# A decoder layer in one kernel: batch 1's shift rows stacked from the bound, cross output copies on ScalarE, norms reordered

## The chip, the cores and the metric

The kernel runs on 1 core of one Trainium2 chip. The metric is the device time of one execution in microseconds (us). A core has TensorE (PE in the profile; PEld are its weight loads), VectorE (DVE), ScalarE (ACT), GpSimd (POOL) and SyncE (SP), which issues nearly all transfers here. Each engine takes its own instructions in the order in which they are written; engines meet at semaphores.

## The reference

One decoder layer on 4 batches of 256 tokens of 128 features. Every sub-layer adds its input and is normed after that (mean and variance over the features). Cut to what matters:

```
# 1 self attention in chunks of 128 tokens, 16 heads of 8
s_intra = q k^T / sqrt(8) per chunk;   intra = softmax(s_intra) v
inter   = softmax over the means of k of this and earlier chunks, times the means of v
x1 = norm(x + (intra + inter) wo + bo)
# 2 cross attention on a context of 1601 tokens, 16 heads of 8
q = x1 Wq + bq; k = ctx Wk + bk; v = ctx Wv + bv
x2 = norm(x1 + softmax(q k^T / sqrt(8)) v Wo + bo)
# 3 experts: the best 2 of 8, weighted by the softmax of their two gate values, and a shared one
swiglu(h) = (h w1) * sigmoid(h w1) * (h w2) @ w3
x3 = norm(x2 + sum of gate * swiglu_e(x2) + swiglu_shared(x2))
```

## The kernel before, in words

**Three stages, one TensorE queue.** Self attention runs in 8 ticks of two units each (a unit is a batch and 4 of its 16 heads); `SELF_JOBS` says which other jobs stand at the end of each tick. Cross attention runs in 208 steps: 4 batches, 4 groups of 4 heads, 13 tiles of 128 context rows. A step is four score matmuls (L671), one exponent of 1024 columns on ScalarE (L920) and four value matmuls (L684). `CROSS_JOBS` says at which step each other job stands: projections of the remaining context (`keys`, `values`), queries, output projections, gates, and the expert matmuls of the batches already through (`hidden`, `expert_out`, from step 72 on). Behind step 208 the rest of the experts runs alone; this is the tail.

**A turn of four steps** of cross attention is issued on TensorE as scores of m and m + 1, values of the four steps before, scores of m + 2 and m + 3, then the jobs of the four steps. Where a group of heads ends inside these values, the jobs of m and m + 1 come between its last values and the first of the next group, which wait until the output bank is copied:

```
values_of([v for v in behind if v // KT == first_group])
if rest:
    jobs_of(m, m + 1); values_of(rest); scores_of(m + 2, m + 3); jobs_of(m + 2, m + 3)
else:
    scores_of(m + 2, m + 3); jobs_of(m, m + 1, m + 2, m + 3)
```

The copy of this bank (L1090, `copy_cross_o`) stands in VectorE's queue ahead of the jobs of step m. ScalarE takes exponents m, m + 1, m + 2, m + 3 and then its share of the jobs of the four steps.

**Ring.** Jobs write to three PSUM banks in turn (`PLACE`); a job waits until the job three places earlier is copied out.

**Keys.** Each of 16 chunks of keys (four to a batch) is split into three bf16 parts (VectorE L1037 to L1047, the last part on GpSimd, L1327; for chunks 0 to 3 ScalarE makes the first copies), stored to DRAM (`store_keys`) and loaded again in groups of heads (`load_group`) to one of three slots. The key range (`key_bounds`, L1149 and L1151) is the largest absolute value of a batch's keys; with the queries it gives the `bound` of the scores (L624), whose negative is the softmax shift. The shift is split in three as well, and `stack_shifts` puts it in three rows of the query operand `qst` by three transfers of 8 KB (L391). `gap` judges whether the bounds are too loose: batch 0 by itself, batches 1 to 3 together; only then `exact2` computes exact maxima (a branch that this input does not take). `shift_split` counts the judgements.

**SyncE's order** around the change: keys 8 to 11, group 4, keys 12 to 15, group 5, `exact_keys(1)`, `stack_shifts(1)`, the nine expert weights (L451), group 6, then queries and shifts of batch 2, and so on.

**Norms** (`norm`, L1109 to L1129 on VectorE): statistics and a seed of 1 / sqrt on VectorE; three Newton steps and the subtraction either on VectorE ("here") or on GpSimd (L309 to L317, L1361). Here are the norm of batch 0 after self attention, the one of batch 3 after cross attention, and the last one.

## Time and profile before

| | us |
|---|---|
| median of 3 runs (lowest to highest) | 455.71 (452.44 to 457.84) |
| the profiled execution | 457.26 |
| its span, first to last instruction | 455.5 |
| busy in the span: PE / PEld | 395.2 / 271.6 |
| busy in the span: ACT / DVE / POOL | 260.5 / 199.3 / 89.8 |

The span is nearly the whole time of an execution. Busy times of different engines overlap. A row of the timeline shows the start of a piece of work, its length, the engine and line, what it writes and reads, how many instructions are merged, and in brackets how long the engine had been idle and who released it. The granted clock is TensorE's, in tenths of full speed (2.4 GHz); 5 is its lower level (1.2 GHz).

### The profile page before, as it was taken

To read this page: it belongs to the slowest core of one execution; us is meant where nothing else is said; L and a number is where in the kernel's file an instruction comes from. 1 tells how busy PE (TensorE), PEld (TensorE's weight loads), DVE (VectorE), ACT (ScalarE), POOL (GpSimd) and SP (SyncE) were. 2 spreads that over 40 slices of the span, in tenths; PEclk is the share of its full clock that TensorE was granted. 3 is DMA by queue.
4 is the path that set the end of the run, shared out by engine and by line. 5 is a ranking of instruction groups with operands and counts; after the bars stand their busy time and mean duration, and the time that the engine had idled before them with its cause. 6 is when DMAs were issued, how large, how long until landed. Compare 5 with 4: busy or idle time off the path is not lost.

```text
span 455.5 us, 9993 instructions
## 1 busy us (share of the span) xinstructions
PE 395.2 (87%) x3950; PEld 271.6 (60%) x3950; DVE 199.3 (44%) x571; ACT 260.5 (57%) x319; POOL 89.8 (20%) x200
## 2 busy tenths in 40 slices
PE   5798687896898749789999999999899999969893
PEld 2686565563564415456667766667675666757792
DVE  2678565466777101123223334223233412275775
ACT  3775243655675627767777767767677676602220
POOL 8839333530222000300000023000021120000300
PEclk9999799998999859989999999999999999988998
DMA  8111743667653695524134552232414000000000
GB/s 252 70 55 55 109 102 63 143 154 128 154 91 106 84 273 103 100 57 78 33 51 63 78 77 37 50 57 42 68 26 69 1 13 1 1 1 2 12 1 12
DMA packets 22712, 32.76 MB, mean 72 GB/s; under 512 B 2712, under 2 KB 15960, under 8 KB 22616
## 3 DMA queue, kind: packets, MB, share of 16 engines
q1 hardware_dynamic: 22256, 31.91, 34.9%
q8 instruction: 32, 0.52, 0.5%
q10 hardware_dynamic: 408, 0.20, 0.2%
q14 instruction: 16, 0.13, 0.1%
HBM read 23.58 MB, written 5.44 MB: 64 GB/s over the span
## 4 chain that ended last, share of the span: by engine, by line
PE 73%; DVE 8%; issue 8%; ACT 6%; DMA 3%; SPq 1%; DVEq 0%; ACTq 0%
PE ps L684 21%; PE ps L671 18%; PE ps L713 12%; PE ps L724 6%; ACT probs L920 4%; PE ps L567 3%; DMA qst<-shp 2%; PE ps L515 2%; PE ps L507 2%; PE ps L471 1%; PE ps L579 1%; PE ps L588 1%; DMA xsT<-in_xT 1%; DVE mid L1254 1%; ACT mid L886 1%
## 5 line engine op out<-in xcount | busy, mean ns | idle before, releaser
L920 ACT ACTIVATE probs<-ps 128x1024 f32<-128x1024 f32 (+1 forms) x208 | 201.1, 1024 | 102.1 <-PE ps L671 102.0
L671 PE MATMUL ps<-qst,kst 96*128 96x256 bf16 (+1 forms) x832 | 114.3, 279 | 14.3 <-ACT probs L920 7.5
L684 PE MATMUL ps<-probs,vst 128*9 128x256 f32 (+1 forms) x1664 | 106.8, 392 | 5.6 <-DVE osb L1090 4.1
L671 PEld LDWEIGHTS ps<-qst,kst 96*128 96x128 bf16 (+1 forms) x832 | 76.8, 100 | 56.3 <-ACT probs L920 25.9
L713 PE MATMUL ps<-xsT,late 128*128 128x256 f32 x288 | 74.6, 391 | 6.3 <-DVE mid L1260 3.6
L684 PEld LDWEIGHTS ps<-probs,vst 128*9 128x9 f32 (+1 forms) x1664 | 40.3, 92 | 54.1 <-issue 17.3
L713 PEld LDWEIGHTS ps<-xsT,late 128*128 128x128 f32 x288 | 51.5, 195 | 15.1 <-DVE mid L1260 3.8
L309 POOL TENSOR_TENSOR root<-rstd 128x2 f32<-128x2 f32 x27 | 5.3, 196 | 269.2 <-DVE rstd L1120 259.2
L1254 DVE SCALAR_TENSOR_TENSOR mid<-mid,ps 128x512 f32<-128x512 f32 x36 | 24.7, 687 | 76.0 <-ACT mid L886 76.0
L886 ACT ACTIVATE mid<-ps 128x512 f32<-128x512 f32 x36 | 21.6, 600 | 38.5 <-PE ps L713 38.5
L724 PE MATMUL ps<-late,mid 128*128 128x128 f32 x288 | 39.8, 281 | 1.8 <-DVE mid L1260 1.3
L724 PEld LDWEIGHTS ps<-late,mid 128*128 128x128 f32 x288 | 37.5, 195 | 5.5 <-DVE mid L1260 2.1
L1260 DVE SCALAR_TENSOR_TENSOR mid<-mid,ps 128x512 f32<-128x512 f32 x36 | 24.8, 688 | 32.3 <-PE ps L713 29.8
L1276 DVE SCALAR_TENSOR_TENSOR xs<-ps,gw,xs 128x128 f32<-128x128 f32 x64 | 19.5, 346 | 25.9 <-PE ps L724 25.7
L1327 POOL TENSOR_TENSOR late<-late 128x400 bf16<-128x400 f32 (+1 forms) x16 | 15.1, 944 | 56.0 <-DVE late L1047 56.0
L837 ACT ACTIVATE probs<-ps 128x1024 f32<-128x1024 f32 x16 | 15.6, 1023 | 11.1 <-PE ps L567 11.1
L1090 DVE COPY osb<-ps 128x256 f32<-128x256 f32 x16 | 6.8, 423 | 32.8 <-PE ps L684 32.7
L567 PE MATMUL ps<-kst 64*128 64x128 f32 x256 | 17.7, 292 | 2.6 <-DVEq L1012 2.6
L1319 POOL TENSOR_SCALAR kst<-probs,cst 128x256 f32<-128x256 f32 x32 | 19.6, 627 | 1.2 <-ACT probs L788 1.1
L567 PEld LDWEIGHTS ps<-kst 64*128 64x128 f32 x256 | 16.2, 202 | 5.2 <-POOL kst L1319 2.9
L588 PE MATMUL ps<-cst,osb 128*128 128x128 f32 x64 | 9.3, 293 | 7.5 <-issue 5.9
L1361 POOL TENSOR_SCALAR xs<-xs,mv,rstd 128x128 f32<-128x128 f32 x18 | 14.8, 830 | 1.0
(155 smaller groups left out, 326.3 us busy)
## 6 DMA issues: line engine op xcount, KB each, us to landing
kst<-key_parts SPq DMA_DIRECT2D x144, 100.1 KB
key_parts<-late SPq DMA_DIRECT2D x12, 300.0 KB, 4.3
late<-in_w_moe SPq DMA_DIRECT2D x9, 384.0 KB, 11.2
late<-in_ctxT SPq DMA_DIRECT2D x4, 800.5 KB, 12.0
qst<-qparts SPq DMA_DIRECT2D x33, 64.0 KB
key_parts<-late SPq DMA_DIRECT2D x4, 300.8 KB, 7.6
kst<-kst SPq DMA_DIRECT2D x2, 300.4 KB
xsT<-in_xT SPq DMA_DIRECT2D x1, 512.0 KB, 3.9
```

The source lines that it names most:

```text
L567: last = pe.matmul(ps[:, 2 * (u % 2) + t, at:at + 128], km[64 * t:64 * t + 64, b % 2, 2 * g + a, c * 128:(c + 1) * 128], qm[64 * t:64 * t ...
L671: last = pe.matmul(ps[0:LK[k], 2 * (m % 2) + j // 2, (j % 2) * S:(j % 2 + 1) * S], kst[0:ROWS, s, j, 128 * k:128 * k + LK[k]], qst[0:ROWS, ...
L684: last = pe.matmul(ps[32 * j:32 * j + VW, O_BANK, 0:S], vst[0:LK[k], b, k, HG * g + j, :], probs[0:LK[k], m % NP, j * S:(j + 1) * S], star ...
L713: last = pe.matmul(ps[:, bank(name), f * S:(f + 1) * S], moe_w[:, e, a * F + f * 128:a * F + (f + 1) * 128], xsT[:, b * S:(b + 1) * S], st ...
L724: last = pe.matmul(ps[:, bank(name), piece * D:(piece + 1) * D], hidden[:, k % 2, f * S + piece * 128:f * S + (piece + 1) * 128], moe_w[:, ...
L837: sc.activation(probs[:, u % 4, :], ps[:, 2 * (u % 2):2 * (u % 2) + 2, :].rearrange("p b n -> p (b n)"), ACT.Exp, scale=SCALE).then_inc(s1 ...
L886: sc.activation(gated[:, k % 2, :], ps[:, bank(("hidden", b, i, 0)), :], ACT.Tanh, scale=0.5).then_inc(tanh_done, 1)
L920: sc.activation(probs[0:LK[k], m % NP, :], ps[0:LK[k], 2 * (m % 2):2 * (m % 2) + 2, :].rearrange("p b n -> p (b n)"), ACT.Exp, scale=SCALE ...
L1254: ve.scalar_tensor_tensor(gated[:, k % 2, :], gated[:, k % 2, :], 1.0, ps[:, src, :], ALU.add, ALU.mult).then_inc(free, 1)
L1260: ve.scalar_tensor_tensor(hidden[:, k % 2, :], gated[:, k % 2, :], 0.5, ps[:, src, :], ALU.mult, ALU.mult).then_inc(free, 1)
L1276: last = ve.scalar_tensor_tensor(xs[:, t, :], ps[:, src, p * D:(p + 1) * D], gw[:, t, EXPERTS[i]:EXPERTS[i] + 1], xs[:, t, :], ALU.mult, A ...
L1319: last = po.tensor_scalar(km[:, b % 2, i, :], kf1[:, b * S:(b + 1) * S], blocks[:, i:i + 1], minus[:, i:i + 1], ALU.mult, ALU.add)
```

## The change

It moves jobs, hands work to other engines and reorders SyncE's queue; what is computed is the same.

1. `stack_shifts(1)` waits for the split bound of batch 1 (`bound_split`) and no longer for the judgement of batches 1 to 3; it stands right behind `stack_queries(1)`. If the judgement asks for exact shifts, `exact_keys(1)` stacks them again, as it does for batch 0.
2. Cross output copies go from VectorE to ScalarE, behind the exponents of m and m + 1, with a semaphore of their own (`o2_copied`).
3. `norm1`, the norm of batch 0 after self attention, becomes a job of tick 4, so that VectorE's copy of tick 3's output comes before it. The norm of batch 3 after cross attention goes to GpSimd like the others.
4. `key_bounds` runs at the end of the fourth key chunk of a batch.
5. Key chunks 4 to 6 and value chunks 4 and 5 go to ticks 4 to 8 of self attention; ScalarE copies out chunks 4 and 5 too. All later chunks, queries, bounds and the judgement come 2 to 6 steps earlier.
6. Gates of batches 0 to 2 come one step later; expert weights are loaded 3 before and 6 behind key group 6; `load_ctx(3)` and some stores come earlier.

```diff
-    4: [("turn_o", 1, 1), ("turn_x", 0), ("queries", 0)],
-    5: [("turn_n", 1, 1), ("bound", 0), ("out", 1, 1), ("gap", 0)],
-    6: [("turn_o", 1, 2)],
-    7: [("turn_n", 1, 2), ("out", 1, 2)],
-    8: [("exact2", 0), ("turn_o", 1, 3)],
+    4: [("norm1",), ("keys", 4), ("turn_o", 1, 1), ("turn_x", 0)],
+    5: [("queries", 0), ("turn_n", 1, 1), ("values", 4), ("bound", 0), ("out", 1, 1)],
+    6: [("gap", 0), ("keys", 5), ("turn_o", 1, 2)],
+    7: [("turn_n", 1, 2), ("values", 5), ("out", 1, 2)],
+    8: [("exact2", 0), ("keys", 6), ("turn_o", 1, 3)],
 }
+ON_SCALAR = 6
...
-    for n in range(4, 4 * B):
-        add((7 * n - 26) // 2, "keys", n)
-        add((7 * n - 22) // 2, "values", n)
+    for n in range(6, 4 * B):
+        if n > 6:
+            add((7 * n - 37) // 2, "keys", n)
+        add((7 * n - 33) // 2, "values", n)
     for b in range(1, B):
-        add(5 + 9 * b, "turn_x", b)
-        add(7 + 9 * b, "queries", b)
-        add(6 + 12 * b, "bound", b)
-    add(44, "gap", 1)
-    add(47, "exact2", 1)
+        add(3 + 9 * b, "turn_x", b)
+        add(5 + 9 * b, "queries", b)
+        add(9 + 9 * b, "bound", b)
+    add(40, "gap", 1)
+    add(43, "exact2", 1)
...
-        add(at + (25 if late else 19), "gate", b)
-        add(at + (29 if late else 22), "gate_exp", b)
+        add(at + (25 if late else 20), "gate", b)
+        add(at + (29 if late else 23), "gate_exp", b)
...
             def stack_shifts(b):
-                if b:
+                if b >= 2:
                     sp.wait_ge(shift_split, 2)
                 sp.wait_ge(q_rows, 1)
                 for i in range(PARTS):
-                    if b == 0:
-                        sp.wait_ge(bound_split, i + 1)
+                    if b < 2:
+                        sp.wait_ge(bound_split, 3 * b + i + 1)
...
             stack_shifts(0)
+            store_keys(4)
+            store_keys(5)
             exact_keys(0)
             sp.wait_ge(shift_split, 1)
             copy_ones(1)
             load_group(1)
-            store_keys(4)
+            store_keys(6)
             copy_ones(2)
             load_group(2)
-            for n in range(5, 8):
-                store_keys(n)
+            store_keys(7)
+            load_ctx(3)
+            store_keys(8)
             load_group(3)
-            load_ctx(3)
             stack_queries(1)
-            for n in range(8, 12):
+            stack_shifts(1)
+            for n in range(9, 13):
                 store_keys(n)
             load_group(4)
-            for n in range(12, 16):
+            for n in range(13, 16):
                 store_keys(n)
             load_group(5)
             exact_keys(1)
-            stack_shifts(1)
...
-            for i, e in enumerate(EXPERTS):
-                sp.dma_start(moe_w[:, e, :], w_moe[e]).then_inc(moe_loaded[i // 3], 16)
             for q in range(6, U):
+                if q < 8:
+                    for i in range((0, 3)[q - 6], (3, E + 1)[q - 6]):
+                        sp.dma_start(moe_w[:, EXPERTS[i], :], w_moe[EXPERTS[i]]).then_inc(moe_loaded[i // 3], 16)
...
+            def copy_cross_o(q):
+                b, g = divmod(q, G)
+                sc.wait_ge(av_done, KT * (q + 1))
+                if g == 0:
+                    until_filled(sc, (*before("turn_o", 2, b), 1))
+                if q == 0:
+                    sc.wait_ge(o_copied, TICKS)
+                sc.activation(osb[:, b % 2, g, :], ps[:, O_BANK, 0:S], ACT.Copy).then_inc(o2_copied, 1)
+
             for m in range(0, LAST, 4):
                 for pair in (m, m + 2):
                     for step in (pair, pair + 1):
                         if step < ALL:
                             cross_exp(step)
+                    for q in range(U):
+                        if pair == copy_slot(q):
+                            copy_cross_o(q)
...
                 ve.tensor_copy(parts[:, 1, :], rest).then_inc(k_part2, 1)
+                if c == 3:
+                    key_bounds(b)
...
-                    norm(CHUNKS * b, CHUNKS, 1, b == B - 1)
-                else:
+                    norm(CHUNKS * b, CHUNKS, 1, False)
+                elif b:
                     until_copied(ve, ("out", 1, b))
-                    norm(CHUNKS * b, CHUNKS, 0, b == 0)
+                    norm(CHUNKS * b, CHUNKS, 0, False)
+
+            def norm1():
+                until_copied(ve, ("out", 1, 0))
+                norm(0, CHUNKS, 0, True)
...
-                for q in range(U):
-                    if m == copy_slot(q):
-                        copy_cross_o(q)
-                for b in range(1, B):
-                    if m == 5 + 12 * b:
-                        key_bounds(b)
...
             def norm12(x, b):
-                if x == 2 and b < B - 1:
+                if x == 2:
                     norm(CHUNKS * b, CHUNKS, 1, b)
```

The waits on the new semaphores, the redone shifts of batch 1 and ScalarE's first copies up to `ON_SCALAR` follow from these.

## Rows read from the trace of the kernel before

**Rows 1.** Page: granted clock in 40 slices; costliest groups, busy and mean ns.

```profile
PEclk9999799998999859989999999999999999988998
...
L684 PE MATMUL ps<-probs,vst 128*9 128x256 f32 (+1 forms) x1664 | 106.8, 392 | 5.6 <-DVE osb L1090 4.1
```

**Rows 2.** Waits of PE: total us, times, longest us.

```profile
PE ps L671 <- DMA qst<-shp: 6.6, 1, 6.6
...
PE ps L684 <- DVE osb L1090: 4.1, 4, 1.8
PE ps L700 <- ACT xsT L871: 3.8, 3, 1.9
```

**Rows 3.** Windows: length, busy us of PE, PEld, DVE, ACT, POOL, clock, DMA.

```profile
205.00:396.00 191.00, 185.08 (x1956) 125.61 (x1952) 58.12 (x169) 136.69 (x157) 16.08 (x56) 1.00 0.27 44
```

**Rows 4.** Timeline of scores, steps 48, 52, 58 and 62 first: start, us, engine, line.

```profile
153.25 1.05 PE L671 MATMUL ps<-qst,kst 96*128 96x256 bf16 x8 [1.44 <-ACT probs L920]
...
165.31 1.87 PE L671 MATMUL ps<-qst,kst 96*128 96x256 bf16 x8 [6.56 <-DMA qst<-shp]
...
176.10 1.05 PE L671 MATMUL ps<-qst,kst 96*128 96x256 bf16 x8
...
181.12 1.05 PE L671 MATMUL ps<-qst,kst 96*128 96x256 bf16 x8
```

**Rows 5.** Timeline: bound of batch 1 and the scores behind it.

```profile
106.76 0.95 PE L624 MATMUL ps<-mid,kabd 128*16 128x256 f32 x2 [3.56 <-DVE kabd L1151]
...
107.64 1.89 PE L671 MATMUL ps<-qst,kst 96*128 96x256 bf16 x8
```

**Rows 6.** Groups by line, shapes apart: busy us, mean ns, idle before.

```profile
L920 ACT ACTIVATE probs<-ps 128x1024 f32<-128x1024 f32 x192 | 186.6, 1024 | 96.0 <-PE ps L671 95.8
...
L871 ACT ACTIVATE xsT<-ps 128x256 f32<-128x256 f32 x4 | 1.6, 388 | 1.4 <-PE ps L691 1.4
...
L515 PE MATMUL ps<-wcross,late 128*128 128x128 f32 x96 | 13.1, 279 | 0.0
...
L507 PE MATMUL ps<-late,wcross 128*128 128x400 f32 x24 | 10.1, 503 | 0.0
```

**Rows 7.** Timeline, self attention: late transposes, next scores, first cross scores.

```profile
48.94 1.94 PE L588 MATMUL ps<-cst,osb 128*128 128x128 f32 x8 [4.59 <-issue]
...
52.93 3.36 PE L567 MATMUL ps<-kst 64*128 64x128 f32 x32
...
72.50 1.04 PE L671 MATMUL ps<-qst,kst 96*128 96x256 bf16 x8
```

**Rows 8.** Instructions of line 1090: ns at least / median / most.

```profile
L1090 DVE COPY osb<-ps x16: 408/424/426, 99.4 to 396.6; 128x256 f32<-128x256 f32 x16
```

**Rows 9.** Timeline of scores around batch 0's gate: steps 68, 72 and 76 first.

```profile
187.95 0.61 PE L671 MATMUL ps<-qst,kst 96*128 96x256 bf16 x4 [0.68 <-ACT probs L920]
...
195.37 1.65 PE L671 MATMUL ps<-qst,kst 96*128 96x256 bf16 x8
...
202.42 1.04 PE L671 MATMUL ps<-qst,kst 96*128 96x256 bf16 x8
```

**Rows 10.** Timeline of the tail: batch 3's norm, transposes, and GpSimd's norm of batch 2.

```profile
405.29 0.17 DVE L1120 TENSOR_SCALAR rstd<-rstd 128x2 int32<-128x2 int32 x1
...
407.77 0.68 DVE L1260 SCALAR_TENSOR_TENSOR mid<-mid,ps 128x512 f32<-128x512 f32 x1
...
408.51 3.78 PE L713 MATMUL ps<-xsT,late 128*128 128x256 f32 x8 [3.60 <-DVE mid L1260]
...
416.54 0.41 PE L691 MATMUL ps<-cst,xs 128*128 128x128 f32 x2 [0.27 <-DVE mid L1254]
...
425.69 0.20 POOL L309 TENSOR_TENSOR root<-rstd 128x2 f32<-128x2 f32 x1 [57.97 <-DVE rstd L1120]
...
428.13 1.89 PE L713 MATMUL ps<-xsT,late 128*128 128x256 f32 x8
429.14 1.59 POOL L1361 TENSOR_SCALAR xs<-xs,mv,rstd 128x128 f32<-128x128 f32 x2
```

More of the change, by code:

```diff
@@ L106, in banks_of @@
 def banks_of(job):
-    if job[0] in ("gate_exp", "inter_exp", "exact2"):
+    if job[0] in ("gate_exp", "norm1", "inter_exp", "exact2"):
         return []
@@ L246, in build @@
         moe_loaded = [sem(f"moe_loaded{i}") for i in range(3)]
-        pool_step, q_rest_masked, bound_split, shifts_redone = (sem(n) for n in ("pool_step", "q_rest_masked", "bound_split", "shifts_redone"))
+        pool_step, q_rest_masked, bound_split = (sem(n) for n in ("pool_step", "q_rest_masked", "bound_split"))
+        shifts_redone = [sem(f"shifts_redone{c}") for c in range(2)]
+        o2_copied = sem("o2_copied")
         first_normed = sem("first_ln1")
-        last_normed = [sem(f"last_ln{i}") for i in (2, 3)]
+        last_normed = sem("last_ln3")
         ln_seeded = [sem(f"ln{i + 1}_seeded") for i in range(3)]
@@ L321, in until_normed @@
                 engine.wait_ge(ln1_done if b else first_normed, b or 1)
-            elif b == B - 1:
-                engine.wait_ge(last_normed[x - 2], 1)
+            elif x == 3 and b == B - 1:
+                engine.wait_ge(last_normed, 1)
             else:
@@ L406, in exact_keys @@
                     sp.wait_ge(max2_taken[c], 2 * H * len(judged_batches[c]) + 2)
-                    if c == 0:
-                        sp.wait_ge(max2_taken[c], 2 * H + 6)
-                        sp.wait_ge(q_stacked[0], 16 * (PARTS * PARTS + PARTS))
-                        for i in range(PARTS):
-                            sp.dma_start(qst[i:i + 1, 0, :, :], shp[:, i, 0:S]).then_inc(shifts_redone, 16)
-                        sp.wait_ge(shifts_redone, 16 * PARTS)
+                    sp.wait_ge(max2_taken[c], 2 * H * len(judged_batches[c]) + 6)
+                    sp.wait_ge(q_stacked[c], 16 * (PARTS * PARTS + PARTS))
+                    for i in range(PARTS):
+                        sp.dma_start(qst[i:i + 1, c, :, :], shp[:, i, batch(c)]).then_inc(shifts_redone[c], 16)
+                    sp.wait_ge(shifts_redone[c], 16 * PARTS)
             def copy_ones(s):
@@ L583, in turn_o @@
                 pe.wait_ge(ld["cst"], 16)
-                pe.wait_ge(o_copied, 2 * (b + 1) if x == 1 else TICKS + G * (b + 1))
+                if x == 1:
+                    pe.wait_ge(o_copied, 2 * (b + 1))
+                else:
+                    pe.wait_ge(o2_copied, G * (b + 1))
                 for i in range(CHUNKS):
@@ L677, in cross_values @@
                 if k == 0:
-                    pe.wait_ge(o_copied, TICKS + q)
+                    pe.wait_ge(o_copied, TICKS)
+                    if q:
+                        pe.wait_ge(o2_copied, q)
                 if k == 0 and g == 0:
@@ L809, in values_out @@
             def values_out(n):
-                if n >= 4:
+                if n >= ON_SCALAR:
                     return
@@ L822, in keys_out @@
             def keys_out(n):
-                if n >= 4:
+                if n >= ON_SCALAR:
                     return
@@ L889, in nothing @@
                 pass
-            pieces = {"inter_exp": inter_exponent, "exact2": nothing, "keys": keys_out, "values": values_out, "means": means_out, "bv": nothing, "inter": nothing, "turn_o": nothing, "turn_n": turn_n_out, "out": nothing,
+            pieces = {"inter_exp": inter_exponent, "exact2": nothing, "norm1": nothing, "keys": keys_out, "values": values_out, "means": means_out, "bv": nothing, "inter": nothing, "turn_o": nothing, "turn_n": turn_n_out, "out": nothing,
                       "turn_x": turn_x_out, "queries": queries_out, "bound": bound_out, "gap": nothing, "turn_y": turn_y_out, "gate": nothing, "gate_exp": gate_exponent,
@@ L1030, in keys_out @@
                     ve.wait_ge(k_split, n - 1)
-                if n < 4:
+                if n < ON_SCALAR:
                     until_copied(ve, ("keys", n))
@@ L1129, in norm @@
                     last = ve.tensor_scalar(xs[:, t, :], xs[:, t, :], mv[:, t, 0:1], rstd[:, t:t + 1], ALU.subtract, ALU.mult)
-                last.then_inc(last_normed[kind - 1] if kind else first_normed, 1)
+                last.then_inc(last_normed if kind else first_normed, 1)
             def residual(x, b):
@@ L1283, in nothing @@
                 pass
-            pieces = {"inter_exp": inter_ratios, "exact2": shift2, "keys": keys_out, "values": values_out, "means": nothing, "bv": bias_out, "inter": inter_out, "turn_o": turn_o_out, "turn_n": nothing, "out": residual,
+            pieces = {"inter_exp": inter_ratios, "exact2": shift2, "norm1": norm1, "keys": keys_out, "values": values_out, "means": nothing, "bv": bias_out, "inter": inter_out, "turn_o": turn_o_out, "turn_n": nothing, "out": residual,
                       "turn_x": nothing, "queries": queries_out, "bound": bound_out, "gap": judge2, "turn_y": nothing, "gate": gate_out, "gate_exp": gate_weights,
```

24 lines of the change are left out of this document (8 added, 16 removed).

## The prediction

> **What bounds the kernel now.** I read the table of busy times first: TensorE is busy for 395 of 455.5 us and no other engine comes near, so time is won only where TensorE stands or runs slowly. The page's slices show where: its granted clock is 0.9 or more of full speed nearly everywhere and falls in the fifth slice (self attention), in four places up to the eighteenth, and in the last five [rows 1]. The waits of TensorE then name what it stood for: a transfer of shift rows, copies of the cross output on VectorE, and the copy ahead of the gate matmul [rows 2]. The timeline around each of these gives the prices. Two more things matter. From 205 to 396 us TensorE is busy for all but some 6 us [rows 3], so this change can win little there. And a turn of cross attention (two pairs of scores, four steps of values, jobs) that has next to no jobs is bound by the chain exponent, scores, values: it lasts 181.12 - 176.10 = 5.02 us [rows 4], though its own matmuls are about 2 x 1.05 + 4 x 0.51 = 4.1 us (0.51 is 106.8 us over 208 steps [rows 1]). So about 0.9 us of jobs per turn is free, and beyond that a job costs its whole length.
>
> **Shift rows of the second batch.** They wait now for the joint judgement of batches 1 to 3 and are issued at the last moment; the first scores of batch 1 (step 52) stand 6.56 us for them. From step 48 at 153.25 to step 58 at 176.10 us is 22.85 us, half-clock matmuls included; at the undisturbed pace this is 2.6 turns, 13.1 us [rows 4]. Afterwards the rows go behind the bound at step 18, some 30 steps ahead of their use: even the 12 us from 153.25 to 165.31, in which the transfer now runs beside the expert weights, is covered by over 40 us. Gain **9.7 us**, bounds 6.6 (the stall alone) and 10.5. The three transfers, and the wait for the bound ahead of them, now stand in SyncE's queue before the stores of key chunks 9 to 12 and key group 4. Group 4 is due at step 52 and could not be issued before step 26, so this has room. Expert weights split in 3 + 6, the six behind key group 6, are due at steps 72 and 88, over 30 us after issue: nothing.
>
> **Key range with the last chunk, and the queries earlier.** The bound matmul of batch 1 stands 3.56 us because VectorE does the key range after a split that waits for ScalarE; the next pair of scores then took 1.89 us, where 1.05 is usual [rows 4, 5]. With the range formed at step 6 this goes: 3.56 + 0.84 = 4.4. But the transposed input of batch 1 (step 12) and its queries (step 14) now fall into one turn, with only one key chunk between them, while ScalarE has two exponents ahead of the copy between: 2 x 1.02 - 0.6 + 0.39 + 0.2 of hand-over, less 0.84 + 0.2 of matmuls, is about 1.1 us of standing; batch 2, with more between, some 0.2 [rows 6]. Net **3.0**, bounds 1.5 and 4.5.
>
> **Key chunks 4 to 6 and value chunks 4 and 5 in self attention, first norm behind the copy.** They are 3 x 0.84 + 2 x 1.09 = 4.7 us of matmul (10.1 us over 12 chunks, 13.1 over 12 [rows 6]). Taken out of cross attention they save 4.7 us, but one turn loses its jobs and lasts 5.02 instead of 4.1: 3.8 net. In self attention TensorE stands 4.59 us at 48.94 because the output copy queues behind the norm of batch 0, and the scores after it run slowly, 32 matmuls in 3.36 us [rows 7]. With the copy first, key chunk 4 and eight transposes (1.9 us) run in that pause; then the turn of batch 0 waits for the norm instead, at about the same time as now. So 2.8 us remain; other pauses of this stage take perhaps 0.8, and cross attention starts about 2.0 us later than 72.50 [rows 7]. The work for chunks 4 and 5 on ScalarE lies under its idle time. Queries of batch 0 come 3 us later, so their stacked rows have about 1 us less room than now; no row shows them late. Net **1.8**; nearest rows for the bounds: nothing absorbed, -1; the whole pause and its slow matmuls gone, +6. I take the low middle, since the norm itself stays on the path.
>
> **Output copies of cross attention on ScalarE.** Saved: the 4.1 us that TensorE stood for VectorE, in four places [rows 2]. The instruction gets no dearer: ScalarE's copy of the same shape takes 388 ns, VectorE's 424 [rows 6, 8]. But ScalarE serves in order, and ahead of the copy stand the exponents of steps m and m + 1. They begin some 0.65 us into a turn (half a pair of scores and a hand-over) and end at 0.65 + 2.05 = 2.7; the copy ends at 3.1. Where the group ends with the turn's first step of values, TensorE is there after 1.05 + 0.5 us and one job. So groups 0 and 4 stand about 0.9 us each, groups 1, 2 and 5 to 14 on average 0.2; 4.1 us again. Behind the copy are the exponents of m + 2 and m + 3, whose scores come later anyhow. Net **0**, bounds -3 and +3.
>
> **Gate one step later.** TensorE stood 3.8 us in three places, because the gate was in the same turn as the transposed input [rows 2]. For batch 0 the turn from 187.95 to 195.37 lasts 7.42, 2.4 too long, and the next, slow at first (1.65 for a pair), lasts 7.05, where 6.1 is the work with the gate added: 0.9 [rows 9]. The other two give 1.9. Gain **5.2**, bounds 3 and 5.5.
>
> **Last norm of the cross attention on GpSimd.** VectorE's Newton steps hold up the product at 407.77 by 407.77 - 405.46 = 2.3 us; TensorE stands 3.60 us and then runs eight matmuls in 3.78 us, where 1.89 is usual [rows 10]. Gain 2.3 + 1.9 = **4.2**. GpSimd needs 430.73 - 425.69 = 5.04 us for the same norm [rows 10], so it ends near 410.5. The transposes that need it stand now at 416.54 and would come, 4.2 to 5 us earlier, at 411.5 to 412.3: covered, by 1 us at the least. What is late next is the ordinary wait of TensorE for the expert products. Bounds 0 and 5.5.
>
> **Sum.** 9.7 + 3.0 + 1.8 + 0 + 5.2 + 4.2 = 23.9 us. The profiled execution took 457.26 us (span 455.5), 1.5 above the median of 455.71; less 23.9 it is 433.4, and against the median 431.8. I take **433**, the upper of the two, since a pause that I have not found can only take away.
>
> **Rivals.** (1) *Boundaries on ScalarE lower the clock: slower.* Twelve of sixteen groups end inside a turn. If each brings a pause like that of the gate, 2.4 us and 0.9 in the next turn [rows 9], they cost 40 us instead of 4.1: 433.4 + 35.5 = 469. It decides from 28 / 12 = 2.3 us per boundary. For it speaks that 3.56 us of standing halved the clock [rows 5]; against it, that I count 0.9 us at the worst. Chance 4%. The Trainium skill, page "TensorE: Matmul & The Clock Gate", section "HAM oscillation — how this bites in real kernels", tells of a loop whose every wait puts the next matmuls on the throttled clock; the trace agrees in kind, at 107.64 [rows 5]. (2) *The norm on GpSimd becomes the wait.* If TensorE reaches the last transposes before 410.5, it stands with the expert matmuls of batch 2 behind it, and the clock may fall again: the 4.2 us are lost, 437.6; with the slow matmuls, 440. Chance 10%. The Trainium skill, page "Perfetto Trace Analysis", section "Optimizing GPSIMD Operations", prefers other engines; the trace agrees on the price, 5.04 against 2.3 us, and what decides here is who waits. (3) *Step 52 still waits*, for key group 4 behind the longer queue, or for the exact-shift branch: 9.7 us lost, 443. For it: SyncE's queue is served in order; against: 26 steps of room. Chance 8%. (4) *VectorE is the wait in self attention*: 5.5 us of key work is added to its queue ahead of the copies; wholly on the path, with a slow stretch: 6 to 8 us, 441. Chance 13%. (5) No gain beyond 1%, several of these together: 5%.
>
> **Numbers.** The forecast has 60%, its own range 426 to 440 by the bounds above. From no change a measurement of this kernel tells about 1%, 451 to 460 us. Slower than that: rival 1, 4%, and 1% for the rest; within: 5%; faster: 90%. The range for 8 in 10 reaches over rivals 2, 3 and 4: 425 to 444.
>
> **What would show it.** No wait of the scores for shift rows, and step 52 at 150 to 155 us; no wait of the bound matmul for the key range, but about 1 us of queries for ScalarE; cross attention beginning at 73 to 76 us; values waiting for output copies by ScalarE, about 4 us in all; no wait of the gate; the granted clock near 1.0 at 150 to 172 and at the start of the tail; last transposes behind GpSimd without a pause. Wrong would it be if step 52 came after 160, or if values stood over 10 us for the copies.

## The result, and the profile after

The changed kernel takes **432.48 us** (median of 4 executions, 429.53 to 434.68) against 455.73 us; the ratio is 0.949, 95% interval 0.941 to 0.957. Timed twice more beside the experiments it took 430.39 us (ratio 0.9445, 0.9405 to 0.9484) and 432.69 us (0.952, 0.9465 to 0.9575). The forecast was 433 us. The profiled execution took 429.53 us, the quickest of its four, with a span of 427.7 us; the one of before, with 455.5 us, was 1.5 us above its median. So the traces differ by 27.8 us, the medians by 23.3. Ratios leave out executions that took over 1.5% longer than the quickest of their kernel in the same group.

The page of the changed kernel: busy times, granted clock in 40 slices, and the values of cross attention (busy us, mean ns, idle before).

```profile
PE 382.9 (90%) x3950; PEld 265.4 (62%) x3950; DVE 188.7 (44%) x538; ACT 268.5 (63%) x341; POOL 94.5 (22%) x214
...
PEclk9999899999999999999999999999999999999997
...
L694 PE MATMUL ps<-probs,vst 128*9 128x256 f32 (+1 forms) x1664 | 101.8, 380 | 2.3 <-issue 2.1
```

Against [rows 1] the clock has lost its dips except in self attention and in the last slice, where TensorE's work has ended. TensorE is busy 12.3 us less with the same matmuls, since fewer of them run at half clock: a value matmul takes 380 ns in the mean, 392 before.

Waits of TensorE in the changed kernel: total us, times, longest us.

```profile
PE ps L694 <- issue: 2.1, 4, 0.6
PE ps L679 <- DMA kst<-key_parts: 1.6, 1, 1.6
PE ps L633 <- DVE kabd L1174: 1.3, 1, 1.3
...
PE ps L627 <- ACT xsT L859: 1.0, 1, 1.0
```

The shift rows and the gate [rows 2] are gone from this list. The first line is the wait for the output copies, now on ScalarE: the profile names no releaser, but each of the four waits ends 0.10 us behind a copy. The second and third were not foreseen: key group 1 arrives late at step 13, and the bound of batch 3 waits for its key range. The last is the wait of the queries of batch 1.

The timeline of the same scores as in [rows 4] (start, us): first of cross attention, then steps 48, 52 and 62.

```profile
71.40 1.04 PE L679 MATMUL ps<-qst,kst 96*128 96x256 bf16 x8
...
143.88 0.61 PE L679 MATMUL ps<-qst,kst 96*128 96x256 bf16 x4 [0.68 <-ACT probs L932]
...
149.00 0.60 PE L679 MATMUL ps<-qst,kst 96*128 96x256 bf16 x4 [0.77 <-ACT probs L932]
...
162.26 1.05 PE L679 MATMUL ps<-qst,kst 96*128 96x256 bf16 x8
```

Step 52 comes 5.1 us behind step 48, a plain turn; before it was 12.06. For the whole span I read the starts of ScalarE's 208 exponents, one for each step, from the timeline, and cut it at five of them (us):

| stretch | before | changed, three profiled executions | change, first of them | predicted |
|---|---|---|---|---|
| start to step 0 | 73.14 | 72.04, 73.69, 70.93 | -1.1 | +2.0 |
| 0 to 48 | 80.76 | 72.59, 74.73, 72.45 | -8.2 | -6.8 |
| 48 to 62 | 27.87 | 18.28, 18.28, 18.28 | -9.6 | -9.7 |
| 62 to 206 | 210.77 | 207.35, 208.57, 207.33 | -3.4 | -5.2 |
| 206 to the end | 62.92 | 57.47, 57.48, 57.48 | -5.5 | -4.2 |
| span | 455.5 | 427.7, 432.7, 426.5 | -27.8 | -23.9 |

The forecast is met by the medians, but in the traces only one stretch is met to a few tenths. The errors of the others, -3.1, -1.4, +1.8 and -1.3 us, cancel only in part: these two traces differ by 3.9 us more than the sum said.

The turn of batch 0's transposed input and the next, which [rows 9] show of before:

```profile
169.09 0.61 PE L679 MATMUL ps<-qst,kst 96*128 96x256 bf16 x4 [0.68 <-ACT probs L932]
...
172.16 1.48 PE L694 MATMUL ps<-probs,vst 128*9 128x256 f32 x24 [0.63 <-issue]
...
175.30 0.61 PE L679 MATMUL ps<-qst,kst 96*128 96x256 bf16 x4 [0.68 <-ACT probs L932]
...
179.49 0.51 PE L710 MATMUL ps<-gatew,xsT 128*128 128x8 f32 x4
...
181.66 1.04 PE L679 MATMUL ps<-qst,kst 96*128 96x256 bf16 x8
```

The gate (L710) stands for nothing. The turn from 169.09 to 175.30 lasts 6.21 us, the next 6.36: 1.2 and 0.7 less than before.

The tail, answering to [rows 10]: products of the experts, GpSimd's subtraction at the end of batch 3's norm, the transposes that need it.

```profile
383.86 1.99 PE L723 MATMUL ps<-xsT,late 128*128 128x256 f32 x8 [1.23 <-DVE mid L1280]
385.69 1.05 PE L734 MATMUL ps<-late,mid 128*128 128x128 f32 x8
...
386.68 1.58 POOL L1375 TENSOR_SCALAR xs<-xs,mv,rstd 128x128 f32<-128x128 f32 x2
...
389.19 0.41 PE L701 MATMUL ps<-cst,xs 128*128 128x128 f32 x2 [0.27 <-DVE mid L1274]
```

The pause is 1.23 instead of 3.60 us and the matmuls behind it run at full clock. The norm ends at 386.68 + 1.58 = 388.26, 0.9 us ahead of the transposes.

### The profile page after: what moved, and what is told of

The parts are those of the page before. It is cut to its first block, busy times and chain, and to the rows that moved or that the text cites. A ratio compares the mean times of both kernels' runs of the same rounds, so it can differ in the third digit from the quotient of the medians.

```text
span 427.7 us, 9995 instructions
## 1 busy us (share of the span) xinstructions
PE 382.9 (90%) x3950; PEld 265.4 (62%) x3950; DVE 188.7 (44%) x538; ACT 268.5 (63%) x341; POOL 94.5 (22%) x214
## 4 chain that ended last, share of the span: by engine, by line
PE 71%; DVE 8%; issue 7%; ACT 7%; DMA 4%; SPq 1%; DVEq 0%; ACTq 0%
PE ps L694 22%; PE ps L679 18%; PE ps L723 12%; PE ps L734 6%; ACT probs L932 5%; DMA kst<-key_parts 3%; PE ps L573 3%; PE ps L521 2%; PE ps L477 1%; PE ps L585 1%; PE ps L513 1%; DVE mid L1274 1%; DMA xsT<-in_xT 1%; ACT mid L898 1%; SPq L366 1%
## 5 line engine op out<-in xcount | busy, mean ns | idle before, releaser
L679 PE MATMUL ps<-qst,kst 96*128 96x256 bf16 (+1 forms) x832 | 112.1, 274 | 12.0 <-ACT probs L932 10.4
L679 PEld LDWEIGHTS ps<-qst,kst 96*128 96x128 bf16 (+1 forms) x832 | 74.6, 99 | 54.0 <-ACT probs L932 29.6
L694 PE MATMUL ps<-probs,vst 128*9 128x256 f32 (+1 forms) x1664 | 101.8, 380 | 2.3 <-issue 2.1
L723 PE MATMUL ps<-xsT,late 128*128 128x256 f32 x288 | 73.0, 384 | 4.0 <-DVE mid L1274 2.7
L313 POOL TENSOR_TENSOR root<-rstd 128x2 f32<-128x2 f32 x30 | 6.5, 218 | 248.5 <-DVE rstd L1139 239.8
L723 PEld LDWEIGHTS ps<-xsT,late 128*128 128x128 f32 x288 | 50.1, 190 | 12.3 <-DVE mid L1274 3.6
L734 PEld LDWEIGHTS ps<-late,mid 128*128 128x128 f32 x288 | 36.6, 191 | 5.0 <-DVE mid L1280 1.8
L1375 POOL TENSOR_SCALAR xs<-xs,mv,rstd 128x128 f32<-128x128 f32 x20 | 16.2, 819 | 1.1
L513 PE MATMUL ps<-late,wcross 128*128 128x400 f32 (+1 forms) x32 | 13.9, 517 | 0.8 <-DVE late L1061 0.4
L521 PE MATMUL ps<-wcross,late 128*128 128x128 f32 (+1 forms) x104 | 14.6, 279 | 0.0
```

Of the source, the lines that this page charges most:

```text
L521: last = pe.matmul(ps[0:LK[t], into, i * D:(i + 1) * D], ctxs[:, b % 2, 128 * t:128 * t + LK[t]], wcross[:, 2, :], start=True, stop=True)
L679: last = pe.matmul(ps[0:LK[k], 2 * (m % 2) + j // 2, (j % 2) * S:(j % 2 + 1) * S], kst[0:ROWS, s, j, 128 * k:128 * k + LK[k]], qst[0:ROWS, ...
L694: last = pe.matmul(ps[32 * j:32 * j + VW, O_BANK, 0:S], vst[0:LK[k], b, k, HG * g + j, :], probs[0:LK[k], m % NP, j * S:(j + 1) * S], star ...
L723: last = pe.matmul(ps[:, bank(name), f * S:(f + 1) * S], moe_w[:, e, a * F + f * 128:a * F + (f + 1) * 128], xsT[:, b * S:(b + 1) * S], st ...
L734: last = pe.matmul(ps[:, bank(name), piece * D:(piece + 1) * D], hidden[:, k % 2, f * S + piece * 128:f * S + (piece + 1) * 128], moe_w[:, ...
```

## The experiments

All but the first undo one part in the changed kernel, or repeat or alter it. Their times belong beside the changed kernel of the same group of runs where there is one. Those of the first four runs have none, and there the ratios to before are compared.

### One part alone: shift rows from the bound

```diff
             stack_queries(1)
+            stack_shifts(1)        # behind bound_split of batch 1
...
             exact_keys(1)
-            stack_shifts(1)
```

The waits on the new semaphores go with it.

> The kernel before with one part of the change: batch 1's shift rows are stacked behind its queries, from the bound. Theory (the stall of 6.56 us drew the clock down around it, so the whole 9.7 us of my first term belongs to it): 446 us; step 48 to step 58 takes 13.3 us instead of 22.85, no wait of the scores for shift rows, clock 1.0 between 150 and 172 us. Rival A (the clock falls there because the turns have few jobs, not because of the stall): only 6.6 us come back, 449 us, and the clock still shows 0.5 to 0.7. Rival B (key group 4 or another transfer is late at step 52 too): a wait of scores for kst in its place, 452 us or more.

Measured: 448.64 us against 456.81, ratio 0.983 (0.979 to 0.988). Scores of steps 48, 52 and 58:

```profile
154.54 1.05 PE L670 MATMUL ps<-qst,kst 96*128 96x256 bf16 x8 [1.45 <-ACT probs L919]
...
159.18 0.60 PE L670 MATMUL ps<-qst,kst 96*128 96x256 bf16 x4 [0.77 <-ACT probs L919]
...
167.41 1.05 PE L670 MATMUL ps<-qst,kst 96*128 96x256 bf16 x8
```

From step 48 to 58 it is 12.87 us, from 22.85: no stall, and no slow matmuls. The clock theory holds, though the time lies nearer to rival A's. The median moved by 8.2 us, the interval gives 5.7 to 9.5, and 9.7 is just outside. In this profile steps 8 to 12 take 10.50 us, 8.05 in the trace before, with half clock from 88.2 us on; how often that happens in either kernel is not shown.

### The part undone: shift rows late in the changed kernel

```diff
-            stack_shifts(1)
...
             exact_keys(1)
+            stack_shifts(1)        # behind the joint judgement
```

> The changed kernel with batch 1's shift rows behind the judgement of batches 1 to 3 again, as before. Theory 1 (the early stacking is what removed the wait): the 9.7 us return, 442 us, step 48 to 58 takes about 22 us again. Theory 2 (the judgement itself now comes at steps 40 and 43 instead of 44 and 47, so rows issued right behind it have about 10 us more; a transfer of 11 to 12 us then lands close to step 52): a stall of 0 to 3 us, 433 to 436 us. By the traces I lean to theory 2.

Measured: 438.43 us, ratio 0.960 (0.956 to 0.964).

```profile
155.57 1.86 PE L681 MATMUL ps<-qst,kst 96*128 96x256 bf16 x8 [4.28 <-DMA qst<-shp]
157.36 3.45 PE L696 MATMUL ps<-probs,vst 128*9 128x256 f32 x32
```

The stall is back, with eight scores at 1.86 us where 1.05 is usual, but it is 4.28 us and not 6.56: the judgement now comes four steps earlier, and the rows with it. By the exponents, steps 48 to 62 take 23.76 us, 5.5 more than the changed kernel and 4.1 less than before. So this part alone took 8 to 10 us from the old kernel (median, and steps 48 to 62: 17.90 from 27.87) and is worth 5.5 in the new one; two parts of the change shortened the same wait.

### Output copies back on VectorE

```diff
-                    for q in range(U):                    # ScalarE, behind exponents
-                        if pair == copy_slot(q):
-                            copy_cross_o(q)
...
+                for q in range(U):                        # VectorE, ahead of the jobs of step m
+                    if m == copy_slot(q):
+                        copy_cross_o(q)
```

> The changed kernel with the cross output copies on VectorE again, ahead of the jobs of step m. Theory (net 0, as predicted: VectorE's lateness costs what the two exponents ahead cost on ScalarE): 432 to 433 us, values wait for the copies 2 to 3 us in all, in one or two places of the key stretch instead of four short pauses. Rival (VectorE, with key work moved, is later than before): waits of 4 to 6 us, 435 to 437 us. Second rival (VectorE is the better place once the key range is off its queue): under 1 us of waits, 431 us.

Measured: 438.03 us, ratio 0.958 (0.9545 to 0.961). TensorE stands 6.1 us for the copies, 3.9 of them at one place. The timeline there, GpSimd first, then VectorE and TensorE:

```profile
123.01 0.94 POOL L1339 TENSOR_TENSOR late<-late 128x400 bf16<-128x400 f32 x1 [4.06 <-DVE late L1059]
123.89 1.21 POOL L1415 MEMSET vst<- 128x208 f32 x3
...
123.18 2.07 DVE L1172 CAST shp<-mid 16x256 bf16<-16x256 f32 x1
...
126.38 0.41 DVE L1104 COPY osb<-ps 128x256 f32<-128x256 f32 x1
...
126.89 1.90 PE L694 MATMUL ps<-probs,vst 128*9 128x256 f32 x16 [3.90 <-issue]
```

In VectorE's queue the copy stands behind a key chunk and the split of the bound. The first cast of this split takes 2.07 us, where the same cast of the batches beside it takes 0.27: it lasts as long as GpSimd works beside it, to 125.10 us (more on this in the last section). So some 1.8 of the 3.9 us are this cast. Steps 26 to 32 take 14.45 us here, 9.20 in the changed kernel. So the rival that VectorE is later than before came true: with the new order of the jobs the copies on ScalarE are worth some 3 to 6 us (0.958 against 0.9445 to 0.952), where the theory had 0.

### The last cross norm back on VectorE

```diff
-                    norm(CHUNKS * b, CHUNKS, 1, False)
+                    norm(CHUNKS * b, CHUNKS, 1, b == B - 1)
```

> The changed kernel with batch 3's norm after cross attention on VectorE again. Theory (Newton steps on VectorE hold up the expert product, the stall lowers the clock): 438 us; from the last cross values to the end 5.5 us longer, expert matmuls stand 3 to 4 us once and then run at half clock. Rival (the stall was there before because the tail began colder; now only the 2.3 us of the steps): 435 us, no half clock behind it.

Measured: 436.14 us, ratio 0.953 (0.950 to 0.956).

```profile
389.84 3.78 PE L723 MATMUL ps<-xsT,late 128*128 128x256 f32 x8 [3.60 <-DVE mid L1280]
393.42 1.92 PE L734 MATMUL ps<-late,mid 128*128 128x128 f32 x8
```

From the exponent of step 206 to the end it takes 62.7 us, nearly as before the change (62.92), against 57.5 in the changed kernel: 5.2 us. The second row is what the prediction missed: the slow stretch goes on into the next eight matmuls, 1.92 us where 1.05 is usual.

### The gates one step back

```diff
-        add(at + (25 if late else 20), "gate", b)
-        add(at + (29 if late else 23), "gate_exp", b)
+        add(at + (25 if late else 19), "gate", b)
+        add(at + (29 if late else 22), "gate_exp", b)
```

> The changed kernel with the gates of batches 0 to 2 and the exponents behind them back one step, in the turn of the transposed input. Theory (the prediction's term): the gate stands again for the copy of the transposed input, 3.8 us in three places, and with the slow matmuls behind it 5.2 us are lost: 435.5 to 437.5, against 430 to 432 for the changed kernel. Rival (half of that gain was given back where the gate stands now, since steps 62 to 206 shortened by 2 to 3.5 us only): 432.5 to 434, the waits of 3.8 us back all the same.

Measured: 435.76 us beside 432.69; ratios 0.960 (0.954 to 0.967) and 0.952. The waits are back, 3.8 us in three places. Around the first of them:

```profile
170.94 2.75 PE L694 MATMUL ps<-probs,vst 128*9 128x256 f32 x24 [0.63 <-issue]
...
176.77 0.61 PE L710 MATMUL ps<-gatew,xsT 128*128 128x8 f32 x4 [1.87 <-ACT xsT L883]
177.24 1.60 PE L679 MATMUL ps<-qst,kst 96*128 96x256 bf16 x8
```

The median lies in the first theory's range, but the changed kernel beside it was slower than expected, too: the two differ by 3.1 us, between the theories. The profile alone would say more (steps 62 to 206 last 213.1 us, 5.7 longer), but 1.3 us of that lie in the first row: 24 matmuls at half clock ahead of the gate, behind a pause of 0.63 us that the changed kernel has too.

### The norm of batch 0 ahead of the copy

```diff
-    4: [("norm1",), ("keys", 4), ("turn_o", 1, 1), ("turn_x", 0)],
+    4: [("keys", 4), ("turn_o", 1, 1), ("turn_x", 0)],     # norm1 in the residual of tick 3
```

> The changed kernel with the norm of batch 0 ahead of VectorE's copy of the output of tick 3, as before the change; everything else as changed. Theory (the norm hides the copy): the transposes of the self output of batch 1 stand some 4 us again and the norm itself ends about 0.7 us earlier; key chunk 4 and eight transposes (1.9 us) no longer fill the pause, so cross attention begins 1.9 to 3 us later than 71.4, at 73.3 to 74.4, and the time is 434.5 to 436. Rival (the norm stays on the path whichever comes first): the transposes stand longer, but the turn of batch 0 stands less by as much; first cross scores at 71 to 72, time 431 to 434.

Measured: 432.66 us beside 430.39; ratios 0.9485 (0.9445 to 0.953) and 0.9445, so the intervals overlap. Late transposes, next scores, first cross scores:

```profile
48.76 1.94 PE L597 MATMUL ps<-cst,osb 128*128 128x128 f32 x8 [3.33 <-issue]
...
51.06 3.79 PE L573 MATMUL ps<-kst 64*128 64x128 f32 x32
...
72.81 1.04 PE L679 MATMUL ps<-qst,kst 96*128 96x256 bf16 x8
```

The pause moves from the turn of batch 0 to the transposes, as both said. Cross attention begins at 72.81, inside the spread of the changed kernel (71.40, 73.05 and 70.29 in its three profiles). The profile of the changed kernel whose 32 scores behind the norm were as slow (3.79 us) begins at 73.05, no earlier. The order is worth between nothing and 2.3 us; the runs do not say more.

### Chunks 4 to 6 and the later jobs at their old steps

```diff
-    4: [("norm1",), ("keys", 4), ("turn_o", 1, 1), ("turn_x", 0)],
-    5: [("queries", 0), ("turn_n", 1, 1), ("values", 4), ("bound", 0), ("out", 1, 1)],
+    4: [("norm1",), ("turn_o", 1, 1), ("turn_x", 0)],
+    5: [("queries", 0), ("turn_n", 1, 1), ("bound", 0), ("out", 1, 1)],
...
-    for n in range(6, 4 * B):
+    for n in range(4, 4 * B):
...
-    add(40, "gap", 1)
+    add(44, "gap", 1)
```

The chunks' stores stand at their old places in SyncE's order, too, and ScalarE copies out only chunks 0 to 3.

> The changed kernel with key chunks 4 to 6, value chunks 4 and 5, queries, bounds and the judgement at their steps of before; the norm of batch 0 stays behind the copy, shift rows come from the bound, copies on ScalarE, gates as changed. Theory (the moved chunks lie in pauses of self attention): cross attention begins at 70 to 71.5, hardly earlier than the changed kernel's 71.4, and then pays 3.8 to 4.7 us for the chunks: step 48 at 147 to 148 instead of 143.9, and 436 to 437 us. Rival (they only change place, as the prediction counted it but for a little): cross attention begins at 67.5 to 69, step 48 at 144 to 145, 432 to 434 us.

Measured: 431.48 us beside 430.39, ratio 0.944 (0.940 to 0.948). Its profiled execution took 436.35 us, far above its median, so only its beginning and the bound of batch 1 are read:

```profile
70.42 1.04 PE L676 MATMUL ps<-qst,kst 96*128 96x256 bf16 x8
...
102.86 0.59 PE L630 MATMUL ps<-mid,kabd 128*16 128x256 f32 x2 [1.74 <-ACT mid L867]
```

The changed kernel's first profile, with the same slow matmuls behind the norm, begins cross attention at 71.40. So 4.7 us of chunk matmuls cost self attention 1.0 us, by one profile of each; that half of the theory holds. The 3.8 to 4.7 us that cross attention should then pay do not show in the median. Why they do not is open. The changed kernel has a wait for key group 1 that this one does not have; it cost 1.8 and 3.9 us in two of its profiles and may be what pays for the rest, but no run shows it. The second row matters for the next experiment: with the key range formed early, but queries and bound at their old steps, the bound of batch 1 still stands 1.74 us, for ScalarE's copy of the queries.

### The key range as a job of its own

```diff
-                if c == 3:
+                if c == 3 and b == 0:
                     key_bounds(b)
...
+                for b in range(1, B):
+                    if m == 8 + 9 * b:
+                        key_bounds(b)
```

> The changed kernel with the key ranges of batches 1 to 3 formed one step ahead of the step of their bound, as a job of their own, instead of with the last chunk of a batch. Theory (the range behind VectorE's queue is what the bound waited for): the bound of batch 1 stands some 2 to 3.5 us again and the scores behind it run slowly, 433.5 to 435. Rival (what mattered was that the queries moved earlier, so that VectorE is through with their split): the bound does not stand, 430 to 432.

Measured: 433.29 us beside 432.69, ratio 0.951 (0.944 to 0.957). The bounds of batch 1 and batch 2:

```profile
106.60 0.61 PE L633 MATMUL ps<-mid,kabd 128*16 128x256 f32 x2
...
120.26 0.60 PE L633 MATMUL ps<-mid,kabd 128*16 128x256 f32 x2 [1.09 <-DVE kabd L1174]
```

The bound of batch 1 does not stand, as the rival said. So its wait of 3.56 us left with the queries, which come two steps earlier while this bound stays at step 18, and not with the place of the range. The bound of batch 2 stands 1.09 us for its range, with full clock behind it; in the changed kernel it does not stand. That is what the range's earlier place is worth here.

### Key group 1 loaded first, and a tuned version

```diff
             store_keys(4)
+            copy_ones(1)
+            load_group(1)
             store_keys(5)
             exact_keys(0)
             sp.wait_ge(shift_split, 1)
-            copy_ones(1)
-            load_group(1)
```

> The changed kernel with one edit: the copy of the ones and the load of key group 1 stand ahead of the store of chunk 5 and of the branch for exact maxima, so the load is issued near 65 us instead of 72. Theory: the wait of the scores of step 13 (1.6 and 2.2 us in two profiles) goes, step 16 comes 4.7 us behind step 13 instead of 6.7 to 8.2; 1.6 to 3.5 us less, 427.5 to 429, and most of the gain of the tuned version (425.7). Rival: what the scores no longer wait for they wait for again at the next point, key group 2 or the values; the time stays within 430 to 432.

Measured: 429.92 us beside 432.69; ratios 0.948 (0.942 to 0.954) and 0.952, inconclusive by themselves. The wait of step 13 is gone, but 6.2 us to step 16 remain and not 4.7, as the queries stand 0.97 us there. The tuned version has this edit and three more:

```diff
-    4: [("norm1",), ("keys", 4), ("turn_o", 1, 1), ("turn_x", 0)],
-    5: [("queries", 0), ("turn_n", 1, 1), ("values", 4), ("bound", 0), ("out", 1, 1)],
+    4: [("norm1",), ("keys", 4), ("values", 4), ("turn_o", 1, 1), ("turn_x", 0)],
+    5: [("queries", 0), ("turn_n", 1, 1), ("values", 5), ("bound", 0), ("out", 1, 1)],
...
-    7: [("turn_n", 1, 2), ("values", 5), ("out", 1, 2)],
+    7: [("turn_n", 1, 2), ("values", 6), ("out", 1, 2)],
...
     for n in range(6, 4 * B):
         if n > 6:
             add((7 * n - 37) // 2, "keys", n)
-        add((7 * n - 33) // 2, "values", n)
+            add((7 * n - 33) // 2, "values", n)
...
-        add(3 + 9 * b, "turn_x", b)
+        add(11 if b == 1 else 3 + 9 * b, "turn_x", b)
...
-        add(9 + 9 * b, "bound", b)
-    add(40, "gap", 1)
-    add(43, "exact2", 1)
+        add(40 if b == B - 1 else 9 + 9 * b, "bound", b)
+    add(44, "gap", 1)
+    add(48, "exact2", 1)
```

> A version that follows from the waits left in the changed kernel: key group 1 loaded ahead of the stores of chunk 5 (its wait at step 13 was 1.6 us), value chunk 4 in tick 4, 5 in tick 5 and 6 in tick 7 of self attention, the transposed input of batch 1 one step earlier (its queries stood 1.0 us for ScalarE), the bound of batch 3 four steps later (it stood 1.3 us for the key range), the judgement after it. Theory: these three waits go, 3 to 4 us, value chunk 6 adds to self attention what it takes from cross attention: 428 to 430 us. Rival: ticks 4 and 5 are full, the value chunks stand in the way of the norm's turn, and cross attention begins 1 to 2 us later: 431 to 434.

Measured: **425.71 us** (425.05 to 430.63) beside 430.39; ratio 0.9365 (0.932 to 0.941). The load and the queries of batch 1 in its timeline:

```profile
65.58 4.05 SPq L366 DMA_DIRECT2D kst<-key_parts  x9
...
91.61 0.59 PE L627 MATMUL ps<-xsT,wcross 128*128 128x256 f32 x2
```

The load is issued 6.4 us earlier than in the changed kernel (71.95). The queries and the bound of batch 3 no longer stand, and cross attention begins at 71.22 in spite of one more chunk of values. Step 16 comes 4.8 us behind step 13. The time lies below the 428 to 430 us that were expected. This is the fastest version of the study.

### The changed kernel twice more

> The changed kernel once more, unchanged, beside the next ones. If its time is a property of the code: 430 to 435 us, first scores of cross attention at 71 to 72 us, step 52 at 149. Theory on its spread: the wait of the scores of step 13 for key group 1 (1.6 us, clock full in the first profile) is so near the point where the clock falls that other executions lose a further 1 to 3 us behind it; the profile would then show that wait at 2 us or more and matmuls at twice their length behind it. Rival: the spread comes from elsewhere; the wait is again 1.6 us, with the clock full around it, and the time is again within 430 to 435.

> The changed kernel a third time, to stand beside the next three. 430 to 433 us. Theory on its spread (a stall of 1.5 us or more sometimes lowers the clock behind it and sometimes not): its steps show again 16 at 6.7 or at 8.2 us behind step 13, and 72 at 6.4 or at 7.6 us behind step 68, nothing between. Rival (the spread is spread over the whole kernel): these stretches differ by tenths, and others by as much.

Measured: 430.39 (429.91 to 441.29) and 432.69 us (428.26 to 433.44). The second profile: scores behind the norm of batch 0, step 13 and the values behind it, and the values at step 70.

```profile
50.66 3.79 PE L573 MATMUL ps<-kst 64*128 64x128 f32 x32
...
91.93 0.61 PE L679 MATMUL ps<-qst,kst 96*128 96x256 bf16 x4 [2.24 <-DMA kst<-key_parts]
92.47 3.00 PE L694 MATMUL ps<-probs,vst 128*9 128x256 f32 x32
...
175.96 2.70 PE L694 MATMUL ps<-probs,vst 128*9 128x256 f32 x24 [0.50 <-issue]
```

The third profile, at the norm of batch 0:

```profile
49.82 0.44 PE L621 MATMUL ps<-cst,xs 128*128 128x128 f32 x2 [3.22 <-DVE xs L1148]
50.19 2.06 PE L573 MATMUL ps<-kst 64*128 64x128 f32 x32
```

Here step 13 did not wait at all, and step 16 came 6.25 us behind it. Turn by turn of four steps the three profiles of the one kernel agree within 0.1 us, but for a few: steps 0 to 8 (10.56, 10.56 and 12.17 us; in the third the matmuls ran at half clock from step 4 on, behind pauses of 0.5 us that the others have as well), 12 to 16 (8.93, 11.08, 7.17) and 68 to 72 (6.47, 7.69, 6.47). So the theory holds in kind, that the spread sits in a few places behind a stall. It falls in its first half, though: step 13 has no two fixed outcomes, and self attention varies as much. Counted from the issue of the load (71.95, 73.60 and 70.84 us), the scores of step 13 were due after 16.09, 16.09 and 17.55 us, and began after 17.69, 18.33 and 17.55. In the third profile the slow matmuls of steps 4 to 8 had made the scores late by themselves, which covers 1.5 us of such a wait.

## Why the prediction was right, and where its steps were not

**Shift rows: right.** 9.7 us predicted, 9.6 in the stretch from 48 to 62, with the mechanism shown by two runs. That the rows would also have come earlier by the earlier judgement was not seen; it changes the share of this part, not the sum.

**Key range and queries: the wait gone as forecast, for another reason.** The bound of batch 1 no longer stands, and the turn of steps 16 to 20 takes 6.79 us, from 11.16: as much less as the 4.4 of the sum, though other jobs of this turn have moved, too. The queries of batch 1 stand 0.97 us for ScalarE (1.1 predicted; the terms given there add up to 0.99). The step that failed is "with the range formed at step 6 this goes": with the range early and the queries late the bound still stands 1.74 us, for ScalarE's copy of the queries, and with the queries early and the range late it does not stand at all. The earlier queries, which the prediction counted as a cost only, took the wait away. The net of 3.0 was not measured by itself. A wait of this kind came up at batch 3, unforeseen, with 1.3 us.

**What was hidden in steps 0 to 48.** The scores of step 13 wait for key group 1. The transfer is issued at 71.95, about as early as before (72.67), but the 13 steps ahead of it have lost their chunks and pass sooner: these scores are due 16.09 us behind the issue, and began 19.76 us behind it before. A moved job uncovers the next transfer. With what runs slowly behind it, it cost 1.8 and 3.9 us in two profiles and nothing in the third (turn of steps 12 to 16: 8.93, 11.08, 7.17). The prediction named SyncE's queue for group 4, not for group 1.

**Self attention: 3 us off in the first profile.** Two steps failed: "the turn of batch 0 waits for the norm instead, at about the same time as now", and "2.8 us remain; other pauses of this stage take perhaps 0.8". Cross attention began at 71.40 instead of some 2 us behind 72.50. The turn of batch 0 and two later groups of transposes, before and then changed:

```profile
50.67 0.63 PE L612 MATMUL ps<-cst,xs 128*128 128x128 f32 x2
...
63.31 1.06 PE L588 MATMUL ps<-cst,osb 128*128 128x128 f32 x8 [1.08 <-issue]
...
71.60 1.06 PE L588 MATMUL ps<-cst,osb 128*128 128x128 f32 x8 [1.65 <-DVE osb L1083]
```

```profile
49.19 0.44 PE L621 MATMUL ps<-cst,xs 128*128 128x128 f32 x2 [3.19 <-DVE xs L1148]
...
61.51 1.06 PE L597 MATMUL ps<-cst,osb 128*128 128x128 f32 x8 [0.46 <-issue]
...
70.50 1.06 PE L597 MATMUL ps<-cst,osb 128*128 128x128 f32 x8 [0.38 <-issue]
```

The norm does stay on the path, as said. But before, eight transposes at half clock, 1.94 us [rows 7], stood between it and the turn; now they run in 1.07 us inside the pause, and the turn comes 1.5 us earlier. The pauses ahead of the later transposes shrank as well, with a key chunk ahead of each. The chunks cost 1.0 us, and not 2.0.

**Output copies: predicted 0, measured 2.0 in standing.** TensorE stood 4.1 us for the copies and stands 2.1. The step that failed is the price of a boundary inside a turn: the groups put at 0.9 us stand 0.50 and 0.63, and of the other ten, put at 0.2 each, two stand 0.45 and 0.56 and the rest at most 0.14. (The list in the prediction names 14 groups, though 12 end inside a turn.) What the move is worth in the new order is more, as the copies left on VectorE cost 6.1 us of standing there.

**Gate: predicted 5.2, about 3.1 to 3.4.** No wait is left, but the turn that lost it lasts 6.21 us and not the 5.02 of [rows 4]: behind the wait for the gate stood those for ScalarE's copy (0.63, from 0.18) and for the exponents (0.68 at 175.30, from none). The mis-sized term is the 2.4 us of this turn, of which 1.2 came.

**Last norm: predicted 4.2, 5.2 to 5.5 measured.** The half-clock stretch was longer than the eight matmuls that I counted; the next eight gave 0.9 us more, and the first of the group after them 0.15. The margin of 1 us for GpSimd's norm was 0.9, and the norm took 5.0 us there, as said.

**Rivals.** Rival 1, pauses at every boundary, did not come: four of sixteen, 0.6 us at most. Rivals 2 and 3 show no wait. Rival 4, VectorE as the wait in self attention, is excluded by the start of cross attention. On rival 1's clock the Trainium skill, page "TensorE: Matmul & The Clock Gate", section "HAM oscillation — how this bites in real kernels", tells of a loop in which every wait puts the next matmuls on the throttled clock. The traces here agree only in part: behind the 3.2 us of standing at the norm of batch 0 the next 32 matmuls were slow in two profiles of the changed kernel (3.31 and 3.79 us) and ran at full clock in the third (2.06).

Together: the term for the shift rows, 9.7 of 24 us, held in size and in cause, and the last norm and the gate in cause. The others were off by up to 3 us each. That the median came within 0.5 us of the forecast is in part luck: some of these errors cancelled, and the 3.9 us by which the sum was short between the two traces are less than the executions of the changed kernel differ by (429.53 to 434.68).

## What to carry to other kernels

Price a stall together with the matmuls at half clock behind it, as far as these reach. Price a move by what limits the place next: the turn that loses a wait falls to its second limit, and the transfer that was just in time is late when the steps ahead of it get shorter. A part undone in the new kernel and a part done alone in the old one can give different sums (5.5 and 8 to 10 us here), so a share belongs to a part only with the order it was measured in.

## What the runs showed of the hardware

The same stall of the same kernel does not always lower the clock. Behind 3.2 us of standing at the norm of batch 0 the next 32 matmuls took 3.31, 3.79 and 2.06 us in three executions (granted clock 0.66 of 2.4 GHz from 49 to 54 us, 0.50 from 50 to 55 and 1.00 from 49.8 to 52.8). A pause of 0.50 to 0.63 us at step 70 was followed by 24 matmuls in 1.48 us seven times and in 2.70 to 2.75 us four times. In one of these four the two transposes ahead of the pause were already slow (0.56 us instead of 0.44), so there the clock had fallen before it. What decides it, these runs do not show. It makes, with the landing of one group of transfers, a spread of some 6 us between three profiles of one kernel (spans of 426.5 to 432.7 us).

The nine loads of key group 1, issued at the same place of the program, let the waiting scores begin 16.14 to 18.82 us behind the first issue in the eight profiles (of the changed kernel and its variants) in which TensorE stood for them.

The first cast of the split of a bound on VectorE (16x256, f32 to bf16; three to a profile, 42 in all) took 0.27 us in each of the 25 cases in which GpSimd had nothing to do, and 0.75 to 2.12 us in the 17 in which GpSimd ran a subtraction or memsets beside it. In each of the 17 it ended 0.14 to 0.15 us behind GpSimd's last instruction of that stretch. This is a pattern in the timelines; no run moved GpSimd's work away to test it.
